# A two-layer decoder on eight cores: queue order of key weights, bias products from diagonals, the order of two key chains, and a second inverse buffer

## The chip, the cores and the metric

The kernel runs on the 8 cores of one Trainium2 chip. Each core computes one of the 8 batch entries (128 tokens of width 128, 120 context rows) with the same program and the same weights, and no core waits for another. The metric is the device time of the slowest core, in microseconds. Each core has TensorE (PE; its weight loads are listed as PEld), VectorE (DVE), ScalarE (ACT), GpSimd (POOL) and SyncE (SP), each with its own instruction order. They hand over by semaphores. Transfers are issued by SP and by ScalarE, each into its own DMA queue.

## What is computed

Two layers, each of three blocks, each block added to its input:

```python
x = x + linear_attention(ln(x))            # 16 heads of 8: phi = elu + 1, out = phi(Q)(phi(K)^T V) / phi(Q) sum phi(K)
x = x + cross_attention0(ctx, ln(x))       # 16 heads of 64; keys and values from ln(ctx) and ln(ln(x)); mask; ln of the result
x = x + experts(ln(x))                     # 32 experts of 64, 8 taken by a sigmoid router, and a shared one
x = x + retention(ln(x))                   # 8 heads of 128, half rotated; silu(Q) silu(K)^T * decay, @ silu(V); group norm
x = x + cross_attention1(ctx, ln(x))       # 8 heads of 64; the context's keys are rotated
x = x + feed_forward(ln(x))                # ternary weights, gelu
```

Q, K and V of the linear attention, its output and the router have biases (bq, bk, bv, bo, br). All arithmetic is in float32.

## The kernel before

The kernel is written by hand: each engine's program is one list of instructions with its waits, and the order in that list is the order of execution. There is no loop over data, since 128 tokens fit the 128 partitions; loops run over heads, pairs of heads and experts. All weights are brought to SBUF once, and the eight PSUM banks are handed out by number. `keep_warm(columns, bank)` on TensorE issues products of a constant tile whose results nobody reads.

*Start.* SP issues x, the context, a row of biases (`bias`), two mask rows, the output weights with the expert table (`wo` to `experts`), then the first cross attention's values, queries and output weights, and later the rest. ScalarE issues the constants (`con`), the weights wk, wq, wv (`lin_in`), the group mask (`groups_in`), and as its fourth the first cross attention's key weights (`k0_in`). All pieces of one weight array are column ranges of one wide array in HBM. VectorE does the statistics of x (L809, L814), the normalisation (L850), the context's statistics (L852 to L854), the copy of the transposed input hT (L856), the context's normalisation (L863), and then the features of keys and queries (L866 to L875). TensorE transposes, waits for the weights and the bias row, and makes K, Q and V (L387, L353 and again L387), with a bias as a product of a row of ones with one row of `bias` (L388, and L349 for bo and br). Behind it come the key-value sums, the denominator (L353), the numerator, the mask column, the first four context key products, the output product (again L353, at its helper `add_to`), the other four key products and the context's values.

*Cross attentions* (`cross(a, stage)` on each engine, a = 0, 1). TensorE projects queries and keys, in two groups g (`queries_keys`), then makes guards (`guard`, L489: rough scores in reduced precision from which VectorE takes row maxima, L921), values, and, for each unit of four heads: scores (L506, L509), subtraction of the maxima (`take_off`, L520), weighing of values (`weigh`, L564) and row sums (`sums`, L541). ScalarE takes the exponentials (L1254 to L1257) and the inverse of the sums as exp(-ln) (L1265, L1269) into one tile `inverse`; VectorE multiplies it into `o_t` (L804); TensorE projects (`project`, L573). GpSimd adds the context's and the tokens' probabilities of all units but the last (`added`, L1427). The last unit's are added by VectorE into `p_t` for a = 0, and summed by TensorE from two tiles for a = 1.

*Experts.* GpSimd rotates the second cross attention's context keys (L1436, L1440) as soon as ScalarE has copied them out (`cx_k1_out`), beside the norm ahead of the experts: L825 is the normalisation, L983 the copy of hT. The router's weights are ready at L1032 (`mo_w`). ScalarE reads the rotated keys at L1330. L659 and L685 are the last products.

*Retention.* VectorE multiplies the rotated halves of queries and then of keys with cosine and sine (L804) and adds them (L1062, L801); ScalarE takes SiLU (L1338 kept halves, L1343 rotated halves, L1348 values); TensorE makes the scores from the kept halves (L709) and from the rotated ones (L721), and the result (L741).

Of the lines that the change touches, these set the order at the start:

```python
            keep_warm(BANK, 6)
            pe.wait_ge(s["lin_in"], 16)
            pe.wait_ge(s["bias_in"], 16)
            h_ready(LINEAR)
```

Of the kernel before, what the change touches and what calls it, by code (L numbers as in the profile page):

```python
# [59 lines left out]
def columns(*names):  # L60
# [8 lines left out]
VEC, NVEC = columns(("bq", 1), ("g_x0", 1), ("b_x0", 1), ("g_l0", 1), ("b_l0", 1), ("g_x1", 1), ("b_x1", 1), ("g_l1", 1),  # L69
# [3 lines left out]

BIAS, NBIAS = columns(("bk", D), ("bv", D), ("br", E), ("bo", D))
# [10 lines left out]

TABLES = (ACT.Silu, ACT.Ln, ACT.Gelu, ACT.Sqrt)
# [6 lines left out]
    "x_in", "con_in", "lin_in", "bias_in", "groups_in", "block_in", "ctx_in", "mask_in", "rows_in",  # L93
# [6 lines left out]
    "res_ok", "bias_ok",  # L100
# [27 lines left out]
def build_program():  # L128
# [5 lines left out]
    x_d, ctx_d, mask_d = given("x", [S, D]), given("ctx", [S2, D]), given("mask", [1, S2], U8)  # L134
    con_d, lin_d, rows_d = given("con", [128, NCON]), given("lin", [128, NLIN]), given("rows", [128, NROWS])
    bias_d = given("bias", [1, NBIAS])
    xat0_d, moe_d, down_d = given("xat0", [128, NXAT0]), given("moe", [128, NMOE]), given("down", [128, NDOWN])
# [4 lines left out]
    with ctx:  # L142
# [9 lines left out]
        bias = sb("bias_sb", [1, NBIAS])  # L152
# [7 lines left out]
        cst, cag, crstd = sb("cst", [S2, 6]), sb("cag", [S2, 2]), sb("crstd", [S2, 2])  # L160
# [33 lines left out]
        ln_sum, inverse = sb("ln_sum", [128, 2 * S]), sb("inverse", [128, 2 * S])  # L194
# [74 lines left out]
        def group_no(a, g):  # L269
            return 2 * a + g  # L270
# [30 lines left out]
        def _(sp):  # L301
# [3 lines left out]
            def piece(tile, src, table, first, last, done):  # L305
                lo, hi = table[first][0], sum(table[last])
                sp.dma_start(tile[:, lo:hi], src[:, lo:hi]).then_inc(s[done], 16)
# [8 lines left out]
            piece(xat0, xat0_d, XAT0, "q", "q", "q0_in")  # L316
            piece(xat0, xat0_d, XAT0, "o", "o", "o0_in")
            piece(rows, rows_d, ROWS, "g_o0", "sinX", "rows_in")
            load(ffn[:], ffn_d, "ffn_in")
            load(xat1[:], xat1_d, "xat1_in")  # L320
            piece(moe, moe_d, MOE, "wr", "wg", "moe_in")
            piece(moe, moe_d, MOE, "wu", "wu", "up_in")
# [7 lines left out]
        def _(pe):  # L330
# [54 lines left out]
            def biased(out, w, m, name):  # L385

                mm(out, w, m, start=True, stop=False, skip_group_check=True)  # L387
                return mm(out, ones_f[0:1, :], part(bias, BIAS, name), start=False, stop=True, skip_group_check=True)  # L388

            biased(bank(2, D), hT[:], part(lin, LIN, "wk"), "bk").then_inc(s["la_k"], 1)  # L390
            add_to(bank(1, S), part(lin, LIN, "wq"), hT[:]).then_inc(s["la_q"], 1)
            biased(bank(7, D), hT[:], part(lin, LIN, "wv"), "bv").then_inc(s["la_v"], 1)
            pe.wait_ge(s["cx_norm"], 1)
            tr(bank(4, S2), cn[:], ident[0:S2, 0:S2]).then_inc(s["cx_turned"], 1)
            lay(bank(0, D), x[:])
            lay_bias(bank(0, D), "bo", start=False)
            keep_warm(BANK + S, 6)


# [1139 lines left out]
```

## Time and profile before

| | before |
|---|---|
| median of 3 runs | 105.99 us (105.98 to 106.02) |
| profiled execution | 105.07 us; span of its slowest core 103.5 us |
| spans of the cores | 98.8 to 103.5 us |
| mean granted clock of the cores | 0.943 to 1.000 |
| busy: PE, PEld, DVE, ACT, POOL | 91%, 68%, 54%, 52%, 17% |
| chain that ended last, by engine | PE 68%, DVE 10%, issue 6%, ACT 6%, DMA 5% |
| DMA | 10.15 MB in 2601 packets |

The profile shows one execution on its slowest core, core 5, from its first instruction to its last. TensorE's share contains the `keep_warm` products, 65 of them with 18.6 us, so a high share alone says little. The chain follows the last instruction back to what released it at each step. The granted clock is the share of full speed (2.4 GHz) that TensorE was allowed; the cores differ in it, since each core's own activity sets it.

### The profile page before, as it was taken

What the parts mean: (1) busy time and instruction counts of PE and PEld (TensorE: products, weight loads), DVE (VectorE), ACT (ScalarE), POOL (GpSimd) and SP (SyncE); (2) the same over time, 40 slices, a digit from 0 to 9 for tenths busy, and PEclk for the clock granted to TensorE, in tenths of its full rate; (3) what the DMA queues carried; (4) which work ended last, traced back from release to release, by engine and by line L of the source; (5) the groups of instructions that cost most, each with busy time, mean ns of one, the idle gap of its engine ahead of it and who ended that gap; (6) DMA issues with size and microseconds to landing.
All of it is one profiled execution on the core that took longest, in us unless ns stands there. A gap on an engine that the chain in (4) does not pass through costs nothing.

```text
span 103.5 us, 2301 instructions; the slowest of 8 cores (98.8 to 103.5 us)
## 1 busy us (share of the span) xinstructions
PE 94.5 (91%) x732; PEld 70.2 (68%) x732; DVE 55.5 (54%) x170; ACT 54.0 (52%) x122; POOL 17.8 (17%) x26
## 2 busy tenths in 40 slices
PE   4959999999999999978999998999999889988990
PEld 1326697797678687838999973958843766763670
DVE  4356213169777596555488993692474385034241
ACT  0504136974695477836477807089121644585480
POOL 5222002640153600192000001003100100400000
PEclk9999557999999999996699999999999999999997
DMA  1799999999999710000000000000000000000000
GB/s 34 131 266 216 253 385 362 303 311 305 312 353 338 252 40 0 0 6 0 0 3 0 0 0 6 0 0 0 6 0 0 0 3 0 3 0 9 0 0 25
DMA packets 2601, 10.15 MB, mean 98 GB/s; under 512 B 292, under 2 KB 1181, under 8 KB 1949
## 3 DMA queue, kind: packets, MB, share of 16 engines
q1 hardware_dynamic: 2013, 9.13, 27.9%
q10 hardware_dynamic: 576, 0.87, 4.1%
q8 instruction: 6, 0.10, 0.4%
q14 instruction: 6, 0.05, 0.2%
HBM read 9.94 MB, written 0.07 MB: 97 GB/s over the span
## 4 chain that ended last, share of the span: by engine, by line
PE 68%; DVE 10%; issue 6%; ACT 6%; DMA 5%; SPq 1%; DVEq 1%; ACTq 0%
PE psum L335 37%; DMA bias_sb<-bias 5%; PE psum L564 4%; PE psum L520 3%; PE psum L506 3%; PE psum L509 2%; PE psum L489 2%; PE psum L741 2%; PE psum L353 2%; PE psum L573 2%; PE psum L659 2%; PE psum L359 2%; DVE o_t L804 2%; PE psum L541 2%; DVE t_lt L897 1%
## 5 line engine op out<-in xcount | busy, mean ns | idle before, releaser
L335 PE MATMUL psum<-warm_b 128*128 128x512 bf16 (+2 forms) x65 | 18.6, 417 | 2.1 <-DVE warm_b L829 1.5
L335 PEld LDWEIGHTS psum<-warm_b 128*128 128x128 bf16 x65 | 6.6, 106 | 8.4 <-issue 4.6
L1156 ACT ACT_TABLE_LOAD x8 | 10.3, 1283 | 3.1 <-DVE v L843 3.0
L335 PE MATMUL psum<-hT,moe_sb 128*128 128x128 f32 x66 | 9.6, 312 | 0.0
L335 PEld LDWEIGHTS psum<-hT,moe_sb 128*128 128x128 f32 x66 | 9.2, 226 | 0.0
L1427 POOL TENSOR_TENSOR p_s<-p_c,p_l 128x512 f32<-128x512 f32 x4 | 5.1, 1276 | 16.7 <-ACT p_l L1257 13.1
L921 DVE TENSOR_REDUCE nmax<-psum 128x4 f32<-128x992 f32 x6 | 7.1, 1188 | 1.2 <-PE psum L489 1.2
L804 DVE TENSOR_TENSOR o_t<-psum,inverse 128x128 f32<-128x128 f32 x12 | 2.9, 286 | 8.1 <-ACT inverse L1269 8.1
L335 PEld LDWEIGHTS psum<-hT,xat_sb 128*128 128x128 f32 x48 | 5.6, 191 | 1.4 <-issue 1.3
L335 PE MATMUL psum<-hT,xat_sb 128*128 128x128 f32 x48 | 6.1, 280 | 0.2 <-DVE hT L1120 0.2
L1318 ACT ACTIVATE arena<-psum,con_sb 128x128 f32<-128x128 f32 x16 | 4.6, 369 | 2.7 <-PE psum L335 2.7
L804 DVE TENSOR_TENSOR arena<-psum,rows_sb 128x512 f32<-128x512 f32 (+1 forms) x7 | 4.0, 610 | 3.5 <-PE psum L721 2.1
L995 DVE SCALAR_TENSOR_TENSOR arena<-psum,con_sb,arena 128x128 f32<-128x128 f32 x16 | 4.7, 344 | 2.2 <-PE psum L335 1.5
L1400 POOL TENSOR_TENSOR wv_lo<-xat_sb,wv_hi 128x512 fp32r<-128x512 f32 x3 | 3.8, 1271 | 9.6 <-ACT wv_hi L1204 9.6
L564 PE MATMUL psum<-p_c,v_c 120*64 120x128 f32 x48 | 5.0, 281 | 0.3 <-DVE o_t L804 0.2
L506 PE MATMUL psum<-aq,ak 64*120 64x128 f32 x48 | 5.2, 289 | 0.0
L564 PE MATMUL psum<-p_l,v_l 128*64 128x128 f32 x48 | 4.8, 272 | 0.0
L506 PEld LDWEIGHTS psum<-aq,ak 64*120 64x120 f32 x48 | 3.6, 179 | 1.9 <-issue 1.9
L509 PE MATMUL psum<-aq,ak 64*128 64x128 f32 x48 | 4.7, 272 | 0.0
L1254 ACT ACTIVATE p_c<-psum,mcol 120x512 f32<-120x512 f32 x4 | 2.7, 683 | 3.5 <-PE psum L520 3.5
L804 DVE TENSOR_TENSOR diag<-con_sb,nmax 128x512 fp32r<-128x512 f32 x6 | 4.2, 693 | 0.6
L520 PE MATMUL psum<-diag,ones_r 128*128 128x512 f32 x12 | 4.4, 446 | 0.1
(239 smaller groups left out, 193.4 us busy)
## 6 DMA issues: line engine op xcount, KB each, us to landing
xat_sb<-xat SPq DMA_DIRECT2D x3, 512.0 KB, 10.2
ret_sb<-ret SPq DMA_DIRECT2D x1, 1536.0 KB, 24.5
xat_sb<-xat SPq DMA_DIRECT2D x1, 1280.0 KB, 12.3
moe_sb<-moe SPq DMA_DIRECT2D x1, 1104.0 KB, 15.2
down_sb<-down SPq DMA_DIRECT2D x1, 1088.0 KB, 21.2
moe_sb<-moe SPq DMA_DIRECT2D x1, 1024.0 KB, 17.6
rows_sb<-rows SPq DMA_DIRECT2D x1, 568.0 KB, 10.5
xat_sb<-xat ACTq DMA_DIRECT2D x1, 512.0 KB, 7.9
```

The lines of the kernel that those rows point to most:

```text
L335: return mm(out, w, m, start=True, stop=True)
L506: mm(bank(b + h, rows=slice(0, S2))[:, i * S:(i + 1) * S], ak[half, p, 0:S2], aq[half, p, :], start=(i == 0), stop=False, skip_group_check ...
L509: mm(bank(b + h)[:, (2 + i) * S:(3 + i) * S], ak[half, p, S2:KEYS], aq[half, p, :], start=False, stop=False, skip_group_check=True)
L520: last = mm(split(bank(b + h), 2), ones_r[:], wide(m[:, 2 * h * S:2 * (h + 1) * S], 2), start=False, stop=True, skip_group_check=True)
L564: last = mm(weighed_in(a, u, i)[half, :], v[a][:, 4 * u + 2 * i + h, :], p[u % 2][0:rows_, at:at + S], start=((i == 0 or u == units - 1) a ...
L804: return V.tensor_tensor(out, a, b, ALU.mult)
L921: V.tensor_reduce(out, src, AX_X, ALU.max, negate=True).then_inc(s["at_max"], 1)
L995: V.scalar_tensor_tensor(out=out, in0=up, scalar=b, in1=g, op0=ALU.add, op1=ALU.mult)\
L1156: A(warm[:, at:at + 1], ones_f[0:1, 0:1], func)
L1318: A(si[:, j, i * S:(i + 1) * S], bank(1 + j % 2)[:, i * S:(i + 1) * S], ACT.Silu, bias=vec("bg", 4 * j + i)).then_inc(s["mo_silu"], 1)
L1400: P.tensor_tensor(wv_lo[:, at], part(tile, table, "v", i * BANK, BANK), wv_hi[:, at].bitcast(F32), ALU.subtract).then_inc(s["wv_lo"], 1)
L1427: P.tensor_tensor(p_s[:], p_c[u % 2][:], p_l[u % 2][:], ALU.add).then_inc(s["at_added"], 1)
```

## The change

- *Transfers.* `bias` and its transfer go. The weight pieces become arrays of their own in HBM (`PIECES`). SP's third transfer is now the first cross attention's key weights; the mask (one transfer of two rows) and `lin_out` go to ScalarE's queue behind `lin_groups`.
- *Biases.* bk, bv, bo and br come with `con` as columns. VectorE makes a diagonal matrix of each (`diagonal`), and TensorE multiplies a full tile of ones with it (`lay_bias`); bk and bv are laid before the weights arrive, and the weight products are added to them.
- *Order of the start.* K, V, Q instead of K, Q, V. VectorE does hT before the context's statistics, and the context's normalisation behind the keys' features. One VectorE step on the keys goes. The output product comes behind three context key products instead of four. `keep_warm` columns up to the context keys fall from 2,688 to 896.
- *Experts.* GpSimd waits for `mo_w` ahead of the rotation of the context's keys.
- *Retention.* GpSimd adds the rotated queries, VectorE only the keys; ScalarE and TensorE take the rotated halves ahead of the values.
- *Second cross attention.* Keys ahead of queries; ScalarE makes one copy of the second group's keys and VectorE the other; VectorE adds the probabilities of both units; the last sums come from one tile.
- *Inverse.* Two tiles, used in turn, in both cross attentions.
- *Warm-up.* Shorter ahead of the transposes of three norms (`RETENTION`, `XATT1`, `FEED`).

```diff
-            load(bias[:], bias_d, "bias_in")
-            for at in (0, HD):
-                load(mrow8[at:at + 1, :], mask_d, "mask_in")
-            piece(lin, lin_d, LIN, "wo", "experts", "block_in")
-            piece(xat0, xat0_d, XAT0, "v", "v", "v0_in")
+            piece(xat0, "xat0_k", "k0_in")
+            piece(xat0, "xat0_v", "v0_in")
...
-            def lay_bias(out, name, start=True):
-                return mm(out, ones_f[0:1, :], part(bias, BIAS, name), start=start, stop=False, skip_group_check=True)
+            def lay_bias(out, what, n, start=True):
+                pe.wait_ge(s["diagonal"], n)
+                return mm(out, ones_f[:], what[:], start=start, stop=False, skip_group_check=True)
...
             lay(bank(1, 2 * S)[:, S:], tiny[:])
-            keep_warm(BANK + 2 * S, 6)
+            lay_bias(bank(2, D), b_k, 1)
+            keep_warm(2 * S, 6)
             turn_h(LINEAR, 0)
+            lay_bias(bank(7, D), b_v, 2)
+            keep_warm(S, 6)
+            pe.wait_ge(s["lin_in"], 16)
+            h_ready(LINEAR)
+            add_to(bank(2, D), hT[:], part(lin, LIN, "wk")).then_inc(s["la_k"], 1)
+            add_to(bank(7, D), hT[:], part(lin, LIN, "wv")).then_inc(s["la_v"], 1)
+            add_to(bank(1, S), part(lin, LIN, "wq"), hT[:]).then_inc(s["la_q"], 1)
             keep_warm(BANK, 6)
-            pe.wait_ge(s["lin_in"], 16)
-            pe.wait_ge(s["bias_in"], 16)
-            h_ready(LINEAR)
...
-            lay_bias(bank(0, D), "bo", start=False)
-            keep_warm(BANK + S, 6)
...
             one(bank(3, D + 1), k_f[:], v_1[:]).then_inc(s["la_kvsum"], 1)
-            keep_warm(BANK + 2 * S, 6)
+            lay(bank(0, D), x[:])
+            pe.wait_ge(s["cx_norm"], 1)
+            tr(bank(4, S2), cn[:], ident[0:S2, 0:S2]).then_inc(s["cx_turned"], 1)
...
+            lay_bias(bank(0, D), b_o, 3, start=False)
...
-            context_keys(0)
+            context_keys(0, (0, 1, 2))
             pe.wait_ge(s["block_in"], 16)
             pe.wait_ge(s["la_o"], 1)
             add_to(bank(0, D), o_T[:], part(lin, LIN, "wo")).then_inc(s["la_out"], 1)
+            context_keys(0, (3,))
             context_keys(1)
...
-                queries_keys(0)
-                if a == 1:
-                    queries_keys(1, "q")
-                    guard(0)
-                    queries_keys(1, "k")
+                    queries_keys(0, ("k", "q"))
+                    queries_keys(1, "k")
+                    guard(0)
+                    queries_keys(1, "q")
...
             kept_scores(range(4))
-            pe.wait_ge(s["re_vs"], 1)
-            pe.wait_ge(s["re_krot"], 2)
-            kept_scores((4, 5))
             pe.wait_ge(s["re_qrs"], 1)
             pe.wait_ge(s["re_krs"], 1)
             rotated_scores(0)
+            pe.wait_ge(s["re_vs"], 1)
+            kept_scores((4, 5))
...
             pe.wait_ge(s["ln_var"], FEED + 1)
-            keep_warm(7 * BANK, 6)
+            keep_warm(5 * BANK, 6)
...
+            def diagonal(out, column):
+                V.tensor_scalar(out[:], ident[:, 0:out.shape[1]], column, None, ALU.mult).then_inc(s["diagonal"], 1)
...
             statistics(x[:]).then_inc(s["ln_var"], 1)
+            dve.wait_ge(s["con_in"], 16)
+            diagonal(b_k, vec("bk"))
+            diagonal(b_v, vec("bv"))
             dve.wait_ge(s["ln_rstd"], LINEAR + 1)
...
+                if a == 1:
+                    dve.wait_ge(s["at_probs"], unit_no(1, 0) + 1)
+                    dve.wait_ge(s["at_sums"], unit_no(1, 0))
+                    add(p_s[:], p_c[0][:], p_l[0][:]).then_inc(s["at_added"], 1)
+                dve.wait_ge(s["at_probs"], unit_no(a, units - 1) + 1)
+                add(p_t[:], p_c[1][:], p_l[1][:]).then_inc(s["at_joined"], 1)
...
+                if kind == "q":
+                    continue
                 dve.wait_ge(s[f"re_{kind}rot"], 2)
...
-                    if n:
-                        act.wait_ge(s["at_normed"], pair_no(a, 2 * u))
+                    if n >= 2:
+                        act.wait_ge(s["at_normed"], 2 * (n - 1))
                     act.wait_ge(s["at_log"], n + 1)
-                    A(inverse[:], ln_sum[:], ACT.Exp, scale=-1.0).then_inc(s["at_inverse"], 1)
+                    A(inverse[u % 2][:], ln_sum[:], ACT.Exp, scale=-1.0).then_inc(s["at_inverse"], 1)
...
             rotated(0, "q")
+            rotated(1, "k")
             retained(0, 7)
-            rotated(1, "k")
             retained(1, 1)
...
+            pool.wait_ge(s["mo_w"], 1)
             for i, name in ((0, "cosX"), (1, "sinX")):
                 pool.wait_ge(s["cx_k1_out"], i + 1)
...
+            pool.wait_ge(s["re_qrot"], 2)
+            for out, at, other, op in ((slice(0, 2 * S), slice(0, 2 * S), slice(2 * S, 4 * S), ALU.subtract),
+                                       (slice(2 * S, 4 * S), slice(2 * S, 4 * S), slice(0, 2 * S), ALU.add)):
+                last = P.tensor_tensor(t_rot[0][:, out], t_cos[0][:, at], t_sin[0][:, other], op)
+            last.then_inc(s["re_qsum"], 1)
...
-            added(1)
```

## Rows read from the trace of the kernel before

**Rows 1.** Spans and clock by core, cores 4 and 5.

```profile
core 4: 98.8 us, clock 1.000
core 5: 103.5 us, clock 0.944
```

**Rows 2.** The page's granted clock of core 5 in 40 slices, in tenths.

```profile
PEclk9999557999999999996699999999999999999997
```

**Rows 3.** Timeline of core 5, start: start us, us, engine, line, operation, [idle before].

```profile
4.80 0.35 DVE L850 TENSOR_SCALAR xn<-x_sb,ag,rstd 128x128 f32<-128x128 f32 x1 [0.80 <-POOL rstd L1384]
...
6.51 0.29 DVE L856 COPY hT<-psum 128x128 f32<-128x128 f32 x1
...
7.23 0.46 PE L387 MATMUL psum<-lin_sb,hT 128*128 128x128 f32 x2 [1.07 <-DMA bias_sb<-bias]
...
18.87 3.81 PE L335 MATMUL psum<-hT,xat_sb 128*128 128x128 f32 x32
```

**Rows 4.** Timeline of core 4, start.

```profile
6.36 0.46 PE L387 MATMUL psum<-lin_sb,hT 128*128 128x128 f32 x2 [0.75 <-DMA lin_sb<-lin]
...
6.75 0.48 PE L388 MATMUL psum<-bias_sb,ones_f 1*128 1x128 f32 x2
...
12.35 0.39 PE L353 MATMUL psum<-lin_sb,o_T 128*128 128x128 f32 x2
...
15.82 3.81 PE L335 MATMUL psum<-hT,xat_sb 128*128 128x128 f32 x32
```

**Rows 5.** Timeline of core 5, norm ahead of the experts and experts.

```profile
43.59 2.35 POOL L1436 TENSOR_TENSOR kx<-kx,rows_sb 128x480 f32<-128x480 f32 x2 [7.49 <-ACT kx L1300]
...
44.90 1.12 DVE L825 TENSOR_SCALAR xn<-res,ag,rstd 128x128 f32<-128x128 f32 x1 [0.70 <-ACT rstd L1163]
...
46.17 0.30 PE L365 MATMUL psum<-con_sb,xn 128*128 128x128 f32 x1 [0.65 <-DVE xn L825]
46.58 0.29 DVE L983 COPY hT<-psum 128x128 f32<-128x128 f32 x1 [0.55 <-PE psum L365]
...
52.64 0.18 DVE L1032 TENSOR_TENSOR w<-w_rest,w 128x32 bf16<-128x32 f32 x1
...
57.62 0.61 ACT L1330 ACTIVATE ak_r<-ak 128x480 fp32r<-128x480 f32 x1
...
60.46 1.10 PE L685 MATMUL psum<-down_sb,arena 128*128 128x128 f32 x8
```

**Rows 6.** Timeline of core 4, experts, first and last.

```profile
43.53 0.29 DVE L983 COPY hT<-psum 128x128 f32<-128x128 f32 x1 [0.55 <-PE psum L365]
...
55.79 1.10 PE L685 MATMUL psum<-down_sb,arena 128*128 128x128 f32 x8
```

**Rows 7.** Transfers by issue, core 5: KB, us from issue to landing.

```profile
xat_sb<-xat ACTq DMA_DIRECT2D x1, 512.0 KB, 7.9
```

**Rows 8.** Timeline of core 5, retention.

```profile
69.85 0.63 ACT L1343 ACTIVATE arena<-arena 128x512 f32<-128x512 f32 x1
...
70.63 0.73 PE L721 MATMUL psum<-arena 32*128 32x128 f32 x16
```

**Rows 9.** Timeline of core 5, end of the first attention, then the second.

```profile
37.42 0.68 DVE L801 TENSOR_TENSOR p_t<-p_c,p_l 128x512 f32<-128x512 f32 x1
...
84.45 0.50 PE L489 MATMUL psum<-ak_r,aq_r 64*128 64x256 f32 x4 [0.47 <-ACT ak L1278]
...
87.88 1.28 POOL L1427 TENSOR_TENSOR p_s<-p_c,p_l 128x512 f32<-128x512 f32 x1 [6.70 <-ACT p_l L1257]
...
91.81 0.42 ACT L1269 ACTIVATE inverse<-ln_sum 128x256 f32<-128x256 f32 x1 [0.33 <-DVE o_t L804]
...
92.83 0.72 PE L573 MATMUL psum<-xat_sb,o_t 128*128 128x128 f32 x4 [0.49 <-DVE o_t L804]
```

**Rows 10.** Timeline of core 5, norm ahead of the feed-forward block.

```profile
95.02 1.67 PE L335 MATMUL psum<-warm_b 128*128 128x512 bf16 x7 [0.39 <-DVE ag L1131]
...
95.81 0.35 DVE L825 TENSOR_SCALAR xn<-res,ag,rstd 128x128 f32<-128x128 f32 x1
```

More of the change, by code:

```diff
@@ L132, in given @@
         return nc.dram_tensor(name, shape, dt, kind="ExternalInput").ap()
[L134 to L137, printed above, removed]
+    x_d, ctx_d, mask_d = given("x", [S, D]), given("ctx", [S2, D]), given("mask", [2, S2], U8)
+    con_d, rows_d = given("con", [128, NCON]), given("rows", [128, NROWS])
+    pieces = {name: given(name, [128, table[last][0] + table[last][1] - table[first][0]])
+              for name, (_, table, first, last) in PIECES.items()}
+    down_d = given("down", [128, NDOWN])
     xat1_d, ret_d, ffn_d = given("xat1", [128, NXAT1]), given("ret", [128, NRET]), given("ffn", [128, NFFN])
@@ L193, in build_program @@
         nmax = sb("nmax", [128, 2, 4])
-        ln_sum, inverse = sb("ln_sum", [128, 2 * S]), sb("inverse", [128, 2 * S])
+        ln_sum, inverse = sb("ln_sum", [128, 2 * S]), [sb(f"inverse{i}", [128, 2 * S]) for i in range(2)]
         diag = [sb(f"diag{i}", [S, 4, S], F32R) for i in range(2)]
@@ L884, in _ @@
             mul(o_T[:], bank(2, S), den[:]).then_inc(s["la_o"], 1)
+            diagonal(b_r, vec("br"))
+            for a in range(2):
+                V.tensor_scalar(gk[:, a:a + 1], vec(f"g_l{a}"), (1 + EPS) ** -0.5, None, ALU.mult)
             def ternary(i, name, steps):
@@ L1165, in _, with piece @@
             act.dma_start(con[:], con_d).then_inc(s["con_in"], 16)
-            for tile, src, (lo, hi), done in ((lin, lin_d, (LIN["wk"][0], sum(LIN["wv"])), "lin_in"),
-                                              (lin, lin_d, (LIN["block"][0], sum(LIN["block"])), "groups_in"),
-                                              (xat0, xat0_d, (XAT0["k"][0], sum(XAT0["k"])), "k0_in")):
-                act.dma_start(tile[:, lo:hi], src[:, lo:hi]).then_inc(s[done], 16)
+            def piece(name, done):
+                _, table, first, last = PIECES[name]
+                act.dma_start(lin[:, table[first][0]:sum(table[last])], pieces[name]).then_inc(s[done], 16)
+            piece("lin_qkv", "lin_in")
+            piece("lin_groups", "groups_in")
+            act.dma_start(mrow8[0:HD + 1:HD, :], mask_d).then_inc(s["mask_in"], 16)
+            piece("lin_out", "block_in")
             act.wait_ge(s["ones_ok"], 1)
@@ L1420, in _, with added @@
             low_h(1)
-            def added(a):
-                for u in range(UNITS[a] - 1):
-                    n = unit_no(a, u)
+            def added():
+                for u in range(UNITS[0] - 1):
+                    n = unit_no(0, u)
                     pool.wait_ge(s["at_probs"], n + 1)
@@ L1525, in _layout @@
     out["ffn"] = pack(FFN, NFFN, up=a["L1_ffn_w_up"].T, down=pairs(a["L1_ffn_w_down"].T))
+    for name, (whole, table, first, last) in PIECES.items():
+        out[name] = np.ascontiguousarray(out[whole][:, table[first][0]:sum(table[last])])
+    for whole in ("lin", "xat0", "moe"):
+        del out[whole]
     return out
```

144 lines of the change are left out of this document (66 added, 78 removed).

## The prediction

> **What bounds the kernel now.** I read the per-core spans first, because the metric is the slowest core. Core 5 spans 103.5 us at a mean granted clock of 0.944, core 4 spans 98.8 us at 1.000 [rows 1]: same program, 4.7 us apart. The row of granted clocks of core 5 shows where: three of the 40 slices, 10.3 to 18.1 us, stand at 5, 5 and 7 tenths, and two more, 46.6 to 51.8 us, at 6 [rows 2]. TensorE there runs at 1.2 GHz for part or all of the slice instead of 2.4. Then the timeline of core 5 beside that of core 4. At the start the reader is to see that the first weight product (L387) waits 1.07 us for the bias row's transfer, and that the copy of the transposed input (L856) comes late, since it stands behind the context's statistics on VectorE [rows 3]. From L387 to the first query product core 5 takes 18.87 - 7.23 = 11.64 us, core 4 takes 15.82 - 6.36 = 9.46 [rows 3, 4]: the slow clock costs 2.18 us there. In the experts, from the copy of hT (L983) to the end of the last products (L685), core 5 takes 46.58 to 61.56 = 14.98 us, core 4 43.53 to 56.89 = 13.36 [rows 5, 6]: the second slow stretch costs 1.62 us. Elsewhere the chain of waits is TensorE at full clock, handing over to VectorE and ScalarE in the norms and at the end of each attention.
>
> **The change part by part**, summed on core 5. Its profiled execution took 105.07 us: the span of 103.5 and 1.57 around it. The median of the runs is 105.99, 0.92 above.
>
> *Start of the first product.* Its wait for the bias transfer goes; next late is the later of hT and the query, key and value weights. hT: without the context's statistics ahead of it the copy can start some 0.4 to 0.6 us before 6.51 [rows 3]. Two diagonal multiplications come ahead of the normalisation (L850); each costs at most that row's 0.35, and VectorE idles 0.80 there for GpSimd, so they are free unless the constants land late; without that cover they cost up to 0.7. TensorE waits for the first diagonal ahead of the transpose and has only warm-up work queued behind the wait. The weights: on core 4 they ended the wait, at 6.36 [rows 4]. They now share the DMA engines early with the first cross attention's key weights (512 KB), third in SP's queue instead of fourth in ScalarE's. SP drops four small issues; the mask and the output weights go behind ScalarE's other pieces and are wanted only at the mask column and at the output product. I take 6.6: -0.6. Bounds: 6.1 (-1.1, hT alone) and, if the weights land only after the 512 KB, the key weights' own 7.9 us [rows 7] counted from the slot of about 2.0 us, so 9.9 (+2.7).
>
> A rule speaks against this edit: the Trainium skill, "DMA: Bandwidth & Descriptors", section "Queues, rings and completion order", says that an engine takes turns between queues by packets of several descriptors. By it a batch of 4 KB key rows goes ahead of each batch of weight rows; at the extreme the start is the 9.9 above. No row of the kernel before shows these two transfers side by side.
>
> *From there to the first query product.* Core 4 takes 5.99 us to the output product (L353 at 12.35) and 3.47 on to the queries [rows 4]. Off the path come the two one-row bias products (about 0.4 each: L388 starts at 6.75, 0.39 behind L387), one VectorE step on the keys, and the context's normalisation, which moves behind the keys' features. The bias products are now 128 rows high and laid before the weights land; only the output bias, about 0.4, stands between the numerator and the context's keys. I take 5.15 to the output product. Behind it five of eight key products are left instead of four, and TensorE must finish these, the first values and the transpose: 3.8 instead of 3.47. So 8.95, -0.5 at full clock. The clock: before it fell, TensorE had waited 1.07 us and run products one row high. Now the waits are shorter and the bias products full, but nearly 1,800 columns of warm-up products go. I expect it still to fall on some core, for less: 1.2 of the 2.18 us; ends 0 and 2.18. Core 5: 11.64 becomes 10.15, -1.5.
>
> *GpSimd's key rotation behind the router's weights.* The experts' normalisation (L825) took 1.12 us while GpSimd multiplied 128x480 tiles from 43.59 to 45.94; it ends right after GpSimd, at 46.02. The same instruction takes 0.35 in the last norm, where GpSimd is idle [rows 5, 10]. A wait for the router's weights (L1032) ahead of GpSimd's work gives back 0.77. The 2.35 and a sum of about 1.2 then run from 52.8 to 56.4 on core 5; ScalarE reads the result at 57.62 (L1330): 1.2 us of cover. Queued behind the wait on GpSimd is nothing before the retention's bias. Without the cover ScalarE's table load and the next norm come later by what is missing. -0.77, ends 0 and -0.77.
>
> *The second slow stretch.* Ahead of it TensorE idled 0.65 us for that normalisation (L365) [rows 5]. This idling all but vanishes, so I take the stretch as gone: -1.6, ends 0 and -1.6.
>
> *Retention.* GpSimd sums the queries while VectorE goes on to the keys. The query sums then take 1.28 instead of 0.68 us, by one 128x512 addition on either engine [rows 9], hidden behind ScalarE's two SiLUs of the kept parts; if these don't hide it, +0.3. ScalarE's rotated keys move ahead of the first values, so they end 0.6 earlier than 70.48 and the rotated scores (70.63) don't wait for them [rows 8]. TensorE is otherwise busy here, only its gaps can go: -0.35, ends +0.3 and -0.6.
>
> *Second attention.* Keys first and one copy less on ScalarE: the second guard, which waited 0.47 for ScalarE at 84.45, starts about 0.4 earlier. At the end probabilities are added on VectorE (0.68) instead of GpSimd (1.28). The last unit's sums are two products instead of four, but now wait for VectorE's addition, by my count some 0.5 us. The wait added on VectorE has only the second addition and the normalisations behind it. The second inverse no longer waits 0.33 for o_t; with these the last projection starts 0.95 before 92.83 [rows 9]. -0.95, ends -0.5 and -1.2. In the first attention the second buffer ends no wait on the path: 0.
>
> *Shorter warm-ups.* In the last norm seven products take 1.67 us from 95.02 and end at 96.69, while xn is ready at 96.16 [rows 10]; five end at 96.2: -0.25, ends 0 and -0.4. The 256 columns off two others lie beside xn: 0.
>
> Sum: -0.6 - 1.5 - 0.77 - 1.6 - 0.35 - 0.95 - 0.25 = -6.0. From the profiled 105.07 that is 99.1, from the median 100.0. The 0.92 between the two is likely more waiting and slow clock of the kind that is partly removed; I take half of it: **99.5 us**.
>
> **The rivals.**
> 1. *No slow clock at all.* For it: core 4 kept its clock with a wait of 0.75 us. Against: the columns taken out. 1.2 less: 98.3.
> 2. *Both slow stretches stay as they are.* For it: the change removes warm-up work along with waits. Against: the wait at L825 has a plain cause that goes. +1.0 and +1.6: 102.1.
> 3. *The key weights hold the first weights back.* +3.3 over the term taken, at the extreme: 102.8; half-way 101.2.
> 4. *The change doesn't do what it says:* the 1.12 of L825 has another cause than GpSimd and stays, and with it the second slow stretch: +2.4, 101.9. Against: it ends 0.08 us after GpSimd does.
> 5. *Slower:* with less warm-up TensorE stays at 1.2 GHz from the first products on and through the first cross attention. Each stretch like that of the experts costs 1.62, so the 6.0 is used up by four stretches beyond the one counted. It decides if TensorE is still slow near 30 us; with five it is 107.6. Against: on core 5 the clock was back at full by 18.1 us, when the dense products came [rows 2].
>
> **How the numbers follow.** Forecast 0.52, rivals 0.17, 0.14, 0.08, 0.05 and 0.04 in their order. The range, 97.2 to 102.0, takes in rival 1 with the other small terms at their good ends and without the half of the 0.92, most of 2 to 4, and leaves out rival 5 and the extremes. About 0.2% is what a measurement of this kernel can tell from no change. Only rival 5 is slower; within 0.2% would need rivals 2 to 4 together. Faster 0.94, same 0.02, slower 0.04.
>
> **What would show it.** L825 in the experts' norm at 0.35; granted clock 1.00 in the experts on all cores; no wait on a bias, the first weight product near 6.6 and the first query product at 17 or before; the second guard without its wait on ScalarE, the last inverse without its wait on o_t. Wrong would be: a first weight product after 8, a slow stretch in the experts, or one in the first attention as long as before.

## The result and the profile after

The changed kernel takes 102.08 us (median of 6 runs, 101.84 to 103.54) where the kernel before takes 105.98: a ratio of 0.962, 95% interval 0.9604 to 0.9636. In some executions of any version the cores of one or both dies run more slowly; ratios, and the times given for the experiments, leave these out, the medians here don't. The forecast was 99.5 with a range up to 102.0: the sign was right, and the gain, 3.9 us, was three fifths of the 6.5 forecast. The median lies 0.08 above the range; by the ratio, 0.962 of the 105.99 that the forecast started from is 101.96, just inside it. The profiled execution took 102.19 us, 100.6 of it on core 1, the slowest. Cores and the page of the changed kernel:

```profile
core 0: 97.9 us, clock 1.000
core 1: 100.6 us, clock 0.959
...
core 5: 97.7 us, clock 0.995
```

```profile
PEclk9999555999999999999999999999999999999996
...
PE 65%; DVE 9%; DMA 8%; issue 6%; ACT 6%; ACTq 2%; POOL 1%; DVEq 0%; POOLq 0%
```

Against [rows 2] the slow stretch in the experts is gone, and the first one is as long as before: three slices, 10.1 to 17.6 us (6.8 us at half clock within them, as on core 5 before). The 8% that the chain gives to DMA are one transfer, the mask. Next the start of core 1 in the timeline (start us, us, engine, line, operation, idle before and what ended it), to be held against [rows 3, 4]:

```profile
6.51 0.90 PE L357 MATMUL psum<-lin_sb,hT 128*128 128x128 f32 x4
...
9.59 0.29 DVE L875 TENSOR_SCALAR kv_b<-lin_sb,psum 128x128 f32<-128x128 f32 x1 [0.61 <-DMA lin_sb<-lin_groups]
...
10.39 0.77 PE L357 MATMUL psum<-q_f,kv_b 128*128 128x128 f32 x2 [1.07 <-DVE q_f L876]
...
11.18 0.28 POOL L1425 TENSOR_SCALAR mrow<-mrow 1x120 bf16<-1x120 uint8 x1 [2.80 <-DMA mrow<-mask]
...
12.05 0.23 PE L337 MATMUL psum<-ones_b,mrow 1*120 1x1 bf16 x1 [0.47 <-POOL mrow L1425]
...
14.06 0.65 PE L357 MATMUL psum<-lin_sb,o_T 128*128 128x128 f32 x2
...
18.85 1.35 PE L337 MATMUL psum<-hT,xat_sb 128*128 128x128 f32 x10
```

The first weight product is early and waits for nothing. Then small transfers are late in turn. The block ones (lin_groups, the group mask of the linear attention), which VectorE needs for the query features, hold TensorE for 1.07 us together with VectorE's own work, which takes 0.80 of it when nothing is late (first experiment); the mask holds it for 0.47. Table by stretch of the same core (stretch, its length, busy time of each engine with its instructions, granted clock, share and rate of the transfers):

```profile
6.51:10.39 3.88, 2.12 (x14) 1.57 (x13) 2.37 (x11) 1.24 (x4) 0.55 (x1) 1.00 0.99 312
10.39:14.06 3.67, 3.20 (x13) 2.92 (x14) 0.69 (x5) 1.10 (x4) 0.57 (x2) 0.50 1.00 296
14.06:17.20 3.14, 3.14 (x14) 2.89 (x14) 0.94 (x4) 1.30 (x3) 0.55 (x1) 0.50 0.99 311
```

In the 3.88 us ahead of the fall TensorE was busy for 2.12; from 10.39 on it had 1.2 GHz, for 6.8 us. The length of that wait doesn't decide it alone: core 3 waited longer and kept 2.4 GHz.

```profile
10.24 0.46 PE L357 MATMUL psum<-q_f,kv_b 128*128 128x128 f32 x2 [1.34 <-DVE q_f L876]
```

Core 0 kept it too and shows the late pieces without the clock:

```profile
6.94 0.68 PE L357 MATMUL psum<-lin_sb,hT 128*128 128x128 f32 x4 [0.79 <-DMA lin_sb<-lin_qkv]
...
10.33 0.46 PE L357 MATMUL psum<-q_f,kv_b 128*128 128x128 f32 x2 [0.80 <-DVE q_f L876]
...
12.54 0.46 PE L357 MATMUL psum<-lin_sb,o_T 128*128 128x128 f32 x2 [0.31 <-DMA lin_sb<-lin_out]
...
16.11 3.81 PE L337 MATMUL psum<-hT,xat_sb 128*128 128x128 f32 x32
```

Here the first weights themselves come 0.79 us late, on this core alone, and the output weights 0.31; over seven of the eight cores this wait is 0.28 to 1.07. So even a core that keeps its clock has its first query product at 16.11, where core 4 of the kernel before had it at 15.82 [rows 4]. The transfers of core 1 by issue (KB, us from issue to landing):

```profile
xat_sb<-xat_k SPq DMA_DIRECT2D x1, 512.0 KB, 7.2
...
lin_sb<-lin_qkv ACTq DMA_DIRECT2D x1, 192.0 KB, 4.3
...
lin_sb<-lin_out ACTq DMA_DIRECT2D x1, 80.0 KB, 9.9
...
lin_sb<-lin_groups ACTq DMA_DIRECT2D x1, 64.0 KB, 7.4
```

From the first query product on the experts with their norm and the last norm go as forecast; the retention and the second attention give less. VectorE's and TensorE's marks on core 1 of the changed kernel, and those marks of core 5 of the kernel before that [rows 5, 9] don't hold:

```profile
44.91 0.35 DVE L818 TENSOR_SCALAR xn<-res,ag,rstd 128x128 f32<-128x128 f32 x1 [0.70 <-ACT rstd L1170]
45.81 0.29 DVE L988 COPY hT<-psum 128x128 f32<-128x128 f32 x1 [0.55 <-PE psum L369]
...
61.47 0.29 DVE L1059 COPY hT<-psum 128x128 f32<-128x128 f32 x1 [0.55 <-PE psum L369]
...
77.39 0.41 DVE L1127 TENSOR_SCALAR hT<-psum,gk,con_sb 128x128 f32<-128x128 f32 x1 [0.56 <-PE psum L369]
...
82.33 0.50 PE L488 MATMUL psum<-ak_r,aq_r 64*128 64x256 f32 x4 [0.69 <-ACT ak L1288]
...
88.26 0.65 PE L337 MATMUL psum<-p_t,ones_f 128*64 128x256 f32 x4 [0.66 <-DVE p_t L794]
...
91.35 0.30 DVE L1133 BATCH_NORM_STATS2 st<-psum 128x6 f32<-128x128 f32 x1 [0.74 <-PE psum L566]
...
94.03 0.29 DVE L1144 COPY hT<-psum 128x128 f32<-128x128 f32 x1 [0.55 <-PE psum L369]
```

```profile
63.87 0.29 DVE L1054 COPY hT<-psum 128x128 f32<-128x128 f32 x1 [0.55 <-PE psum L365]
...
79.77 0.41 DVE L1120 TENSOR_SCALAR hT<-psum,gk,con_sb 128x128 f32<-128x128 f32 x1 [0.56 <-PE psum L365]
...
94.03 0.30 DVE L1126 BATCH_NORM_STATS2 st<-psum 128x6 f32<-128x128 f32 x1 [1.15 <-PE psum L573]
...
96.91 0.29 DVE L1137 COPY hT<-psum 128x128 f32<-128x128 f32 x1 [0.75 <-PE psum L365]
```

With these the two slowest cores can be laid side by side, step by step of the forecast (us):

| step | before, core 5 | after, core 1 | change | forecast |
|---|---|---|---|---|
| to the first weight product | 7.23 | 6.51 | -0.72 | -0.6 |
| from there to the first query product | 11.64 | 12.34 | +0.70 | -1.5 |
| to the experts' hT | 27.71 | 26.96 | -0.75 | -0.77 |
| experts, hT to the next hT | 17.29 | 15.66 | -1.63 | -1.6 |
| retention, hT to hT | 15.90 | 15.92 | +0.02 | -0.35 |
| second attention, hT to the statistics behind it | 14.26 | 13.96 | -0.30 | -0.95 |
| last norm, to its hT | 2.88 | 2.68 | -0.20 | -0.25 |
| sum | | | -2.88 | -6.0 |

The -2.88 are the whole difference of the two profiled executions, 105.07 and 102.19 us. Of the 3.1 us that are missing, 2.2 are in the second line.

### The profile page after: what moved, and what is told of

Same layout as the page of the kernel before. It is cut to its first block, busy times and chain, and to the rows that moved or that the text cites. A ratio compares the mean times of both kernels' runs of the same rounds, so it can differ in the third digit from the quotient of the medians.

```text
span 100.6 us, 2286 instructions; the slowest of 8 cores (97.7 to 100.6 us)
## 1 busy us (share of the span) xinstructions
PE 90.5 (90%) x722; PEld 68.1 (68%) x722; DVE 55.9 (56%) x175; ACT 53.4 (53%) x121; POOL 18.1 (18%) x27
## 4 chain that ended last, share of the span: by engine, by line
PE 65%; DVE 9%; DMA 8%; issue 6%; ACT 6%; ACTq 2%; POOL 1%; DVEq 0%; POOLq 0%
PE psum L337 36%; DMA mrow<-mask 8%; PE psum L557 4%; PE psum L519 3%; PE psum L505 3%; PE psum L566 2%; PE psum L508 2%; PE psum L488 2%; PE psum L734 2%; PE psum L653 2%; PE psum L363 2%; PE psum L369 1%; DVE t_lt L898 1%; PE psum L715 1%; PE psum L703 1%
## 5 line engine op out<-in xcount | busy, mean ns | idle before, releaser
L337 PE MATMUL psum<-warm_b 128*128 128x512 bf16 (+2 forms) x59 | 16.0, 400 | 1.7 <-DVE warm_b L822 1.5
L337 PEld LDWEIGHTS psum<-warm_b 128*128 128x128 bf16 x59 | 5.9, 104 | 7.5 <-issue 4.2
L337 PE MATMUL psum<-hT,moe_sb 128*128 128x128 f32 x66 | 8.0, 277 | 0.0
L337 PEld LDWEIGHTS psum<-hT,moe_sb 128*128 128x128 f32 x66 | 7.6, 192 | 0.0
L1437 POOL TENSOR_TENSOR p_s<-p_c,p_l 128x512 f32<-128x512 f32 x3 | 3.8, 1275 | 10.3 <-ACT p_l L1268 7.9
L1447 POOL TENSOR_TENSOR kx<-kx,rows_sb 128x480 f32<-128x480 f32 x2 | 2.4, 1210 | 14.8 <-DVE w L1037 14.8
```

Source lines behind the costliest of these rows:

```text
L337: return mm(out, w, m, start=True, stop=True)
L1437: P.tensor_tensor(p_s[:], p_c[u % 2][:], p_l[u % 2][:], ALU.add).then_inc(s["at_added"], 1)
```

## The experiments

Ratios are to the kernel before, which was timed again beside each group of runs. Theory A: the pieces that the change puts behind ScalarE's others (and the block ones ahead of them) land late, since 512 KB transfers run beside them from 2 us on; they hold TensorE, and the waits take its clock. Theory B: the missing warm-up products alone take the clock, and the late pieces are covered.

**The small pieces ahead of the key weights.**

```diff
 load(cx[:], ctx_d, "ctx_in")
+load(mrow8[0:HD + 1:HD, :], mask_d, "mask_in")
+piece(lin, "lin_out", "block_in")
 piece(xat0, "xat0_k", "k0_in")
...
 piece("lin_groups", "groups_in")
-act.dma_start(mrow8[0:HD + 1:HD, :], mask_d).then_inc(s["mask_in"], 16)
-piece("lin_out", "block_in")
```

> The mask and the output weights go back to SP's queue, ahead of the key weights; all else is the changed kernel. Theory A (late small pieces: what was put behind ScalarE's other pieces lands late, since 512 KB transfers run beside it from 2 us on): TensorE's waits for the mask (0.19 to 0.67 us on three cores) and for the output weights (0.28 to 1.07 us on seven cores) go; at full clock the output product starts at 12.0 or before instead of 12.4 to 13.2; the block ones stay late (VectorE waits 0.6 to 0.75 for them on two cores); the slow stretch gets shorter; time 100.8. Theory B (the late pieces are covered, the missing warm-up work alone slows the clock): a stretch at half clock on some core as long as now (6.8 us), time 102.0.

99.95 and 100.69 us, ratio 0.9435 (0.9319 to 0.9552). No core waits for the mask, the output weights or the block ones. Core 3, timeline and transfers:

```profile
6.19 0.68 PE L359 MATMUL psum<-lin_sb,hT 128*128 128x128 f32 x4 [0.20 <-DVE hT L857]
...
9.58 0.46 PE L359 MATMUL psum<-q_f,kv_b 128*128 128x128 f32 x2 [0.80 <-DVE q_f L878]
...
11.35 0.46 PE L359 MATMUL psum<-lin_sb,o_T 128*128 128x128 f32 x2
...
14.92 1.80 PE L339 MATMUL psum<-hT,xat_sb 128*128 128x128 f32 x14
```

```profile
lin_sb<-lin_out SPq DMA_DIRECT2D x1, 80.0 KB, 4.0
...
lin_sb<-lin_groups ACTq DMA_DIRECT2D x1, 64.0 KB, 4.2
```

From the first weight product to the queries it takes 8.73 us, and four of the cores have exactly this; six spans are 96.7 to 97.3, where the best of the changed kernel is 97.7. Two points I missed: the block ones come early too (4.2 us instead of 7.4), though their own queue place didn't change, as the key weights are now issued two transfers later; and core 0 still ran 3.4 us at half clock from 11.15 on (span 98.4). Core 2 (span 97.9) had half-clock times in its first products. Theory A holds for the waits; the clock needs more than that.

**One wait ahead of the large transfers.**

```diff
 load(cx[:], ctx_d, "ctx_in")
+sp.wait_ge(s["groups_in"], 16)
 piece(xat0, "xat0_k", "k0_in")
```

> One wait is added: SP issues the key weights and all that follows only when the block ones (lin_groups) have landed. Queues and order stay. Theory A: without the 512 KB transfers beside them the block ones land by 6.5 us instead of 7.6 to 8.9, the mask and the output weights by 9 instead of 11 to 13; no wait of TensorE for either; output product by 12.0; the later transfers land 2 to 3 us later, with no wait for them; time 100.5. Rival (the small pieces are late because of their own queue, the mask's issue of 1 us among it): the output weights still land after 11, time 102.

100.33 to 100.79 us, ratio 0.9457 (0.9391 to 0.9523). Queues and places are those of the changed kernel; only the company is taken away. Over the eight cores the block ones land 3.7 to 4.1 us after their issue and the output weights 2.7 to 3.3, instead of 6.1 to 7.4 and 8.7 to 9.9, and on core 0 the queries start at 14.94. So the late landing comes from the 512 KB transfers beside them, not from their place in ScalarE's queue or from the mask's issue. The price that I hadn't expected is that on three cores a large piece now comes late: key products wait 0.42 and 0.53 us for the key weights on cores 1 and 7, and values 0.6 on core 5.

**The warm-up products alone.**

```diff
 tr(bank(4, S2), cn[:], ident[0:S2, 0:S2]).then_inc(s["cx_turned"], 1)
+keep_warm(3 * BANK, 6)
```

> Three products of 512 columns are put back between the context's transpose and the wait for the query features, where TensorE idles 0.7 to 1.3 us; all else is the changed kernel. Theory B (missing warm-up work slows the clock): no stretch at half clock after the features, the waits for mask and output weights stay; slowest span about 98.7, time 100.2. Theory A: the waits that follow (mask 0.67, output weights 1.07) still let the clock fall on some core; time 101.5 to 102.

102.01 us, in one execution: no gain. The late pieces decide. On core 2 the block ones came so late that VectorE waited 2.01 us for them and TensorE 1.83:

```profile
9.44 0.81 PE L337 MATMUL psum<-warm_b 128*128 128x512 bf16 x3
12.07 0.46 PE L357 MATMUL psum<-q_f,kv_b 128*128 128x128 f32 x2 [1.83 <-DVE q_f L877]
```

This core ran at half clock from 12.8 to 16.1 us; the output weights held six of the others for 0.3 to 1.5 us, the mask two of these for 0.2 and 1.1. Theory B falls as the sole cause.

**Both together.** The diff is that of the first and the third experiment.

> e1_small_first and the three products of e3_warm together. With the late pieces gone the wait for the query features (0.8 us) is the longest idle time left ahead of the first cross attention. My theory: with 0.64 us of warm-up work in it no core falls to half clock after the features; slowest span 97.3, time 98.9. Rival (the clock falls whatever TensorE does there): some core at half clock for 3.4 us or more, span 98.4 to 99, time 100 to 100.5.

98.69 to 98.76 us, ratio 0.9493 (0.9389 to 0.9597; the interval is this wide because the runs of the kernel before scatter on that chip). In the profiled execution all eight spans lie between 96.5 and 97.1 us, and the granted clock falls on no core before its last 1.6 us; in the other three no span is over 97.2. The page of the slowest:

```profile
PEclk9999999999999999999999999999999999999997
```

With the warm-up products in, the late pieces cost a core that keeps its clock 1.4 us and more (98.5 to 99.0 us in the third experiment against 97.1 at most here). With them gone, three warm-up products in the wait for the query features were enough to keep the clock on every core in these four runs. The warm-up products alone don't do it; the moved pieces alone do it in some executions (see the old order below) and lose it on a core in others. This is the steadiest version. Its slowest run lies below every run of the kernel before on that chip (103.33 and more); against the changed kernel, timed at another time, the intervals of the ratios don't touch, but just so (0.9597 and 0.9604).

**The old order of transfers in the changed kernel**, with mask, output weights and first values on SP's queue and the key weights last on ScalarE's:

```diff
 load(cx[:], ctx_d, "ctx_in")
-piece(xat0, "xat0_k", "k0_in")
+load(mrow8[0:HD + 1:HD, :], mask_d, "mask_in")
+piece(lin, "lin_out", "block_in")
...
-act.dma_start(mrow8[0:HD + 1:HD, :], mask_d).then_inc(s["mask_in"], 16)
-piece("lin_out", "block_in")
+lo, w = XAT0["k"]
+act.dma_start(xat0[:, lo:lo + w], pieces["xat0_k"]).then_inc(s["k0_in"], 16)
```

> The changed kernel with the order of transfers of the kernel before: mask, output weights and first values on SP's queue, the key weights last on ScalarE's. Theory A: the block ones land by 7 us, no wait of TensorE for mask or output weights; the key weights land at 9 to 11 and the first context key product, at 10.6, waits for them on some cores by up to 0.5; time as e1_small_first or up to 0.5 more (100 to 100.6). Rival (the third place of the key weights is itself a gain of the change): the key products wait 1 us and more, and the time is 102 or above.

98.75 to 99.71 us, ratio 0.9571 (0.9297 to 0.9845, which takes in the 0.962 of the changed kernel); in the profiled execution no span is over 97.2, and from the first weights to the queries it takes 8.72 to 9.03 us. Not one product waits for the key weights. So by this trace their third place brings nothing, and what came with it costs.

**The same moves in the kernel before, alone.**

```diff
 load(bias[:], bias_d, "bias_in")
-for at in (0, HD):
-    load(mrow8[at:at + 1, :], mask_d, "mask_in")
-piece(lin, lin_d, LIN, "wo", "experts", "block_in")
+piece(xat0, xat0_d, XAT0, "k", "k", "k0_in")
...
+for at in (0, HD):
+    act.dma_start(mrow8[at:at + 1, :], mask_d).then_inc(s["mask_in"], 16)
+lo, hi = LIN["wo"][0], sum(LIN["experts"])
+act.dma_start(lin[:, lo:hi], lin_d[:, lo:hi]).then_inc(s["block_in"], 16)
```

> The kernel before with the change's order of transfers alone: the key weights on SP's queue behind context and bias row, mask and output weights on ScalarE's queue behind the block ones. Theory A: block ones, mask and output weights land 1.5 to 3 us later than before; TensorE waits for the mask or the output weights, 0.3 to 1 us, on most cores, and no wait of TensorE gets shorter; time 106.2 to 107. Rival (what delays them in the changed kernel is another part of it, the contiguous copies or the single mask transfer): landing times as before, time 105.9.

Ratio 1.0029 (0.996 to 1.0097), no difference. The landing times move as theory A says: over the cores the output weights take 10.4 to 11.7 us instead of 7.1 to 8.6, the block ones 4.2 to 7.5 instead of 4.0 to 5.3. But I expected waits on most cores, and there is one large one, for the mask on core 6:

```profile
13.59 0.23 PE L333 MATMUL psum<-ones_b,mrow 1*120 1x1 bf16 x1 [2.27 <-POOL mrow L1416]
```

In the kernel before, the numerator is late enough on most cores to cover late small pieces. The changed kernel, where nothing is late, comes to the mask at 10.2 (core 3 of the first experiment) and not at 11.2 to 13.4 as the kernel before, and finds it missing.

**GpSimd's wait taken out of the changed kernel.**

```diff
-pool.wait_ge(s["mo_w"], 1)
 for i, name in ((0, "cosX"), (1, "sinX")):
```

> GpSimd's wait for the router's weights is taken out (that part of the change undone). My theory: the experts' normalisation takes 1.12 us again instead of 0.35, TensorE waits 0.65 longer ahead of the experts, and on some cores the clock falls in the experts (15.0 us from hT to the last products instead of 13.36); full-clock cores 0.77 later, time 102.9 to 104.5. Rival (the 1.12 had another cause): 0.35 stays, time 102.0.

104.65 to 104.87 us, ratio 0.9856 (0.9794 to 0.9918). The norm takes 1.13 us again, and on cores 0 and 3 the clock falls in the experts, 17.29 us from hT to hT instead of 15.66. Core 0, timeline and stretch:

```profile
45.12 1.13 DVE L818 TENSOR_SCALAR xn<-res,ag,rstd 128x128 f32<-128x128 f32 x1 [0.70 <-ACT rstd L1170]
```

```profile
46.80:64.09 17.29, 16.53 (x130) 15.15 (x130) 11.97 (x42) 10.43 (x28) 1.11 (x2) 0.90 0.00 0
```

**That wait put into the kernel before.**

```diff
 biased(1, "b_o0")
+pool.wait_ge(s["mo_w"], 1)
```

> The kernel before with one line of the change: GpSimd waits for the router's weights ahead of the key rotation. My theory: the experts' normalisation takes 0.35 us instead of 1.12, no core loses its clock in the experts, from hT to the last products 13.4 us on all cores, while the slow stretch after the first weights stays; 0.77 + 1.6 less on the slowest core: 103.6. Rival (only the 0.77 comes, the clock falls there on its own account): 105.2.

103.37 to 104.39 us, ratio 0.9825 (0.9745 to 0.9906). The norm takes 0.35 us on every core and no core's clock falls in the experts. With the norm at 1.12 it fell there on four of eight cores in the kernel before (1, 2, 5 and 7, 17.29 us from hT to hT) and on two in the run above, so the longer norm doesn't cost every core its clock. By the ratios this one line makes nearly half of what the change gained (1.75 of 3.8%; the interval leaves 0.9 to 2.6).

**The second attention.** On top of the first experiment, ScalarE copies the second half's keys ahead of its queries, and the last sums are two products again.

```diff
-for g in range(2):
-    queries(g)
+queries(0)
 if a == 1:
     ...
     A(ak[:, n:2 * n, S2:KEYS], split(bank(5, n * S), n), ACT.Copy).then_inc(s["at_k_out"], 1)
+queries(1)
...
-pe.wait_ge(s["at_joined"], a + 1)
+pe.wait_ge(s["at_probs"], n + 1)
+parts = ((p_c[u % 2], S2), (p_l[u % 2], S))
```

> On top of e1_small_first, two edits of the second attention. ScalarE copies the second half's keys ahead of that half's queries, and the last unit's sums are again two products of both probabilities, without VectorE's addition. My theory: keys first made the second guard wait 0.70 us instead of 0.47, because ScalarE's queries now come last and the key copy stands behind them; and the last sums wait 0.66 for VectorE's addition. Then the guard's wait falls to about 0.4 and the last sums start 0.8 earlier and take 0.4 longer; from hT to the statistics after the attention 13.3 us instead of 13.96. Rival (the guard is bound by the query products, the end by ScalarE's logarithm and exponential): 13.9.

> The edits of e5_second and e6_small_warm together: does this beat both kernels? Full-clock spans 96.1 by my theories; time 98.2 if no core loses its clock, 99.5 to 100 if one does.

The second kernel is the first with the warm-up products. From hT to the statistics both take 13.86 to 13.88 us instead of 13.96: the rival's number, and the theory's 13.3 fell. Its parts came nearer. The guard's wait shrank from 0.70 to 0.56, not to 0.4. The last sums, without a wait on VectorE, start 0.95 us earlier (on core 0 of the second 83.39 - 73.47 = 9.92 us behind hT, on core 1 of the changed kernel 88.26 - 77.39 = 10.87) and take longer; the last inverse ends 0.48 earlier (85.56 - 73.47 = 12.09 against 89.96 - 77.39 = 12.57). Of this, 0.38 is lost in one gap on VectorE, between that inverse and its multiplication into `o_t`. Core 0 of the second kernel:

```profile
85.14 0.42 ACT L1287 ACTIVATE inverse<-ln_sum 128x256 f32<-128x256 f32 x1
...
86.10 0.49 DVE L806 TENSOR_TENSOR o_t<-psum,inverse 128x128 f32<-128x128 f32 x2 [0.87 <-ACT inverse L1287]
```

The gap is 0.54 us (86.10 against 85.56) where the changed kernel has 0.16 (90.12 against 89.96). It is 0.51 to 0.54 on every core of these two kernels; what fills it is not shown. The times are 102.1 (one run) and 98.52 to 99.57 (0.9516, 0.9407 to 0.9624); in the first, three cores have spans of 99.2 to 100.6, where the products took the longer times of the half clock up to 14 to 17 us; in the profiled execution of the second none has. Against the 98.7 of both together no difference is shown.

**The second attention's old order**, with both copies of the second group's keys on ScalarE again, in the kernel with small pieces ahead and warm-up products, and the same with the old last sums:

```diff
-                if a == 0:
-                    queries_keys(0)
+                queries_keys(0)
+                if a == 1:
+                    queries_keys(1, "q")
+                    guard(0)
+                    queries_keys(1, "k")
+                else:
                     queries_keys(1)
                     guard(0)
-                else:
-                    queries_keys(0, ("k", "q"))
-                    queries_keys(1, "k")
-                    guard(0)
-                    queries_keys(1, "q")
...
-                keys(1, (0,))
+                if a == 0:
+                    keys(1, (0,))
...
-                    A(ak[:, n:2 * n, S2:KEYS], split(bank(5, n * S), n), ACT.Copy).then_inc(s["at_k_out"], 1)
+                    for k, done in ((ak_r, "at_k_r"), (ak, "at_k_out")):
+                        A(k[:, n:2 * n, S2:KEYS], split(bank(5, n * S), n), ACT.Copy).then_inc(s[done], 1)
```

> e6_small_warm with the second attention's order of the kernel before (queries of the second half ahead of its keys, the keys' two copies on ScalarE); the sums stay as changed. My theory: keys first is a loss of 0.26: the second guard starts 4.68 us after hT instead of 4.94, and from hT to the statistics after the attention it takes 13.7 us instead of 13.96; time 98.5. Rival (the guard's start doesn't matter, something later ends last): 13.95 and 98.7.

> e9_old_order with the last unit's sums as two products of both probabilities again, as in e5_second. In e5_second that gained 0.1 us at most; if the two add up, the attention takes 13.6 us and the time is 98.4; if TensorE's two further products take the place of VectorE's addition, 13.7 and no change against e9_old_order.

98.96 to 100.22 (0.9411, 0.9335 to 0.9487) and 98.52 to 99.90 us (0.9362, 0.9258 to 0.9466). The stretch from hT to the statistics takes 14.32 and 13.89 us. ScalarE's first key copy and the guard of core 1 of the first:

```profile
77.73 0.39 ACT L1290 ACTIVATE ak_r<-psum 128x256 fp32r<-128x256 f32 x1 [1.05 <-PE psum L339]
...
78.74 0.50 PE L491 MATMUL psum<-ak_r,aq_r 64*128 64x256 f32 x4 [0.74 <-ACT ak L1290]
```

The guard starts 4.95 us behind hT (73.79), as in the changed kernel (4.94) and not as before (4.68): my theory fell. The order of the products is the old one; the copy `ak_r` starts 3.94 us behind hT and in the kernel before 3.66 (83.43 - 79.77), and why is not shown. Up to the end of the last inverse the old order with its copies costs nothing (86.35 - 73.79 = 12.56 us behind hT against 12.57). The whole 0.36 by which 14.32 exceeds 13.96 is the gap on VectorE again, 0.52 us here. Of the 0.43 that the old sums gain on top, 0.29 stand at the end of the last inverse (86.00 - 73.73 = 12.27); the rest is that gap, which is 0.16 there.

## Why the prediction was right, and where it failed

**The start of the first product** was right: 6.51 for 6.6, without a wait. Rival 3's direct price did not come on seven of the eight cores; on core 0 the weights held the first product for 0.79 us, to 6.94.

**From there to the first query product** is the step that failed, and it failed in one sentence: "the mask and the output weights go behind ScalarE's other pieces and are wanted only at the mask column and at the output product". I costed that at nothing from when they are wanted, and never worked out when they would land. The block ones, which don't move in the diff, I didn't cost at all. Rival 3 had the mechanism and the wrong victims: not so much the first weights as what stands behind them. The rule weighed there, of the Trainium skill, "DMA: Bandwidth & Descriptors", section "Queues, rings and completion order", is that an engine takes turns between queues by packets. The runs agree with it for the small pieces: 64 KB take 6.1 to 7.4 us beside the key weights and 3.7 to 4.1 without them; the turns themselves no row here shows. At full clock the work itself was priced well: 8.95 forecast, 8.73 measured once nothing is late. With late pieces it is 9.17 to 9.89 us on the four cores at full clock throughout, and 10.18 and 10.52 on cores 4 and 6, whose first products have half-clock times (1.20 us for 0.68). **The clock** term failed with it. I took 1.2 us, expecting shorter waits; the waits only changed their places, the slow stretch is as long as before, which the prediction named as a sign of being wrong, and core 1 paid 12.34 - 8.73 = 3.6 us for both together. Experiments one, three and "both together" show that the late pieces and the removed warm-up products each have a part.

**GpSimd's rotation** and **the second slow stretch** were right to 0.03 us, and two experiments show the wait as their cause, one by taking it out and one by putting it in. The cover was thinner than the 1.2 us of the forecast: GpSimd's sum ends at 54.62 (53.41 + 1.21) and ScalarE reads it at 55.23, 0.61 later. The forecast had taken both times from core 5, where the slow stretch still put off ScalarE's reading by more than the router's weights.

**Retention** was wrong by all of its 0.35. The view of waits has no wait of TensorE between hT and hT on either kernel's slowest core: it was "otherwise busy", as I wrote, and had no gaps for the change to take.

**The second attention** gained 0.30 instead of 0.95. Its end came as forecast: from the second guard to the statistics 94.03 - 84.45 = 9.58 [rows 9] became 91.35 - 82.33 = 9.02, 0.56 less for 0.55, with VectorE's addition costing 0.66 of wait for the 0.5 I had, and with no wait of the last inverse for o_t. The guard failed: forecast 0.4 earlier, it starts 4.94 us behind hT instead of 4.68. I counted the copy that ScalarE loses and not that the query products now come last: three copies of ScalarE stand behind them (aq_r, aq, ak), where two stood behind the keys. They start 3.65 us behind hT (81.04 on core 1), as the two did (3.66), and end 0.26 later, which is all that the guard lost. Taking one of the three away gave back 0.13. **Shorter warm-ups**: 0.20 for 0.25.

**The half of the 0.92** that I took off between profile and median can't be told apart from the rest. None of the rivals is what happened as a whole: the first slow stretch stayed, as in rival 2, and the second went, as in the forecast. That rival 2's 102.1 meets the measured time is chance, and that 101.96 still falls inside the range is luck: its upper end was set to take in most of rivals 2 to 4, not for late small pieces.

## What to carry to other kernels

When a large transfer is moved forward, list every smaller one that is then in flight beside it, in all queues, and compare its new landing with the moment it is wanted in the changed kernel, not in the old one. A chain that gets shorter uncovers transfers that were just in time, so removing a wait and moving transfers have to be costed together. Taking warm-up work out of a wait that stays puts the clock at risk: here three products in a wait of 0.8 us kept it where some cores had lost it. And when an end time doesn't move, compare a mark inside the stretch: a gain can be there and be lost again behind it, as at the last inverse.

## What the runs showed of the hardware that was not expected

The granted clock's column can't be trusted for the first stretch of a core. In the kernel before with GpSimd's wait, cores by span and clock, then one product of core 1 and of core 5:

```profile
core 1: 102.0 us, clock 1.000
...
core 5: 98.3 us, clock 1.000
```

```profile
12.79 0.77 PE L353 MATMUL psum<-q_f,kv_b 128*128 128x128 f32 x2
```

```profile
10.64 0.46 PE L353 MATMUL psum<-q_f,kv_b 128*128 128x128 f32 x2 [0.22 <-DVE kv_b L880]
```

Both cores show 1.000, yet core 1 is 3.7 us longer, and its products take 0.77 us as those of the changed kernel do at 0.50 of the clock. It ran at 1.2 GHz from the start, with nothing in the column. All eight cores of the changed kernel begin so: their first warm-up product of 512 columns takes 0.63 or 0.64 us at 1.000, the same product behind the values 0.38. Durations of equal products tell it.

One transfer of the mask's two rows took ScalarE 0.93 us to issue on core 1 of the changed kernel, where the three issues ahead of it took 0.40 to 0.45; on SP, on core 3 of the first experiment, it took 0.58.

The gap on VectorE ahead of the last multiplication into `o_t` belongs to the program and not to the execution: it is 0.51 to 0.54 us on every core of the two kernels of the second attention's experiment and of the first with its old order, and 0.16 to 0.18 on every core of the kernel before, the changed one, the first experiment, both together and the old order with the old sums. An instruction load in the gap is not seen: on core 0 of the kernel with all edits no DMA packet moved from 84.5 to 86.5 us. Its cause stays open.
